# Expert layers with the two weight halves in one wide matmul, cleaning on VectorE, and the first routing rows loaded after the border

## What was changed

The high and the low half of the second layer's weights lie side by side, and the second layer takes two matmuls for each pair instead of three: one of 512 columns (high hidden by both weight halves, into two halves of a PSUM bank) and one of 256 (low hidden by high weights); DVE adds the two PSUM halves. A result tile now fills a bank, so the first layer has three slots instead of four. Scaling by the probability moves from ACT to DVE. ACT normalises the next rows after the block's eight ReLU pairs and not amid them. Next weights are cut by ACT (high) and DVE (low) in another order. Blocks of two tiles gather two. The last block finishes tile by tile. In the routing stage the first four groups are loaded and measured behind the border, not before it. In the edge stage ACT handles the last chunk after the aggregation of the step, and two loads are issued ahead of the wait for that chunk's stores.

```diff
+            next_receivers(STEPS - 1)
+            next_embedding(STEPS)
             for a in range(2):
                 sp.wait_ge(x1_out[(NC - 1) % RING][a], 16 * ((NC - 1) // RING + 1))
             sp.sem_inc(stored, 1)
-            next_receivers(STEPS - 1)
-            for g in range(STEPS, EG):
+            next_receivers(STEPS)
+            for g in range(STEPS + 1, EG):
                 next_embedding(g)
                 next_receivers(g)
             constants.wait(sp)
             sp.wait_ge(writes_in, 16)
-            for g in range(early.U):
-                early.load(sp, g)
...
-                if 2 * n - 2 < STEPS:
+                if 2 * n - 2 <= STEPS:
...
-                if STEPS <= g + 7 < EG:
+                if STEPS < g + 7 < EG:
...
-                if g + 1 == STEPS:
-                    add_own_rows(2 * g + 1)
-                    store_rows(NC - 1, 1)
...
                 if g + 1 < STEPS:
                     add_own_rows(2 * g + 1)
                 rows_by_direction(g + 1, (2, 3))
+                if g + 1 == STEPS:
+                    add_own_rows(2 * g + 1)
                 take_upd(g - 1)
+            store_rows(NC - 1, 1)
...
                         node_coefs(BATCH[NC - 1])
                     messages(g)
                 for n in range(EG):
+                    if coefs_step(n) == g:
+                        edge_coefs(n)
+                for n in range(EG):
                     if statistics_step(n) == g:
                         edge_statistics(n)
-                for n in range(EG):
-                    if coefs_step(n) == g:
-                        edge_coefs(n)
 
             def statistics_step(n):
-                return (n - 3) // 2 if n < STEPS else n - 6
+                if n >= SLOTS:
+                    return n - 5
+                return (n - 3) // 2 if n <= STEPS else n - 6
...
-            for g in range(early.U):
-                early.statistics(nc, v, g, early.stats)
...
         @block.sync
         def _(sp):
-            for g in range(U, NG):
-                sp.wait_ge(turned, g - U + 1)
-                sp.wait_ge(stats_ready, g - U + 1)
-                early.load(sp, g)
+            for g in range(NG):
+                if g >= U:
+                    sp.wait_ge(turned, g - U + 1)
+                    sp.wait_ge(stats_ready, g - U + 1)
+                if g % U == 0:
+                    needed = sp.value_load(writes.of_rows[0:1, g + U - 1:g + U], min_val=64,
+                                           max_val=32 * EG + 64)
+                    for h in range(2):
+                        sp.wait_ge(writes.scattered[h], needed)
+                        sp.sem_inc(spare_sp, 1)
+                sp.dma_start(rows[:, g % U], x1_v[g]).then_inc(rows_in[g % U], 16)
...
-            nc.vector.tensor_copy(stats[:, :U * GT], early.stats[:]).then_inc(stats_ready, U)
...
+            statistics(0)
             for g in range(NG):
-                if U <= g + 1 < NG:
-                    early.statistics(nc, v, g + 1, stats).then_inc(stats_ready, 1)
+                if g + 1 < NG:
+                    statistics(g + 1)
                 turned_half(g)
...
         self.b2_row = io["b2"]
@@ -1426,25 +1430,25 @@
...
-    def cut(self, n):
-        return slice(n * self.CUT, (n + 1) * self.CUT)
+    def raw_cut(self, n):
+        raw = self.raw[:, n * self.CUT:(n + 1) * self.CUT]
+        return raw if n < self.W1 // self.CUT else raw.rearrange("p (f c) -> p f c", c=D)
+
...
-        nc.scalar.copy(self.hi[s][:, self.cut(n)], self.raw[:, self.cut(n)]).then_inc(self.hi_ready, 1)
+        nc.scalar.copy(self.half_cut(s, n, 0), self.raw_cut(n)).then_inc(self.hi_ready, 1)
...
-    def split_own(self, nc, engine, tensor_tensor, e, s, n, highs):
-        engine.wait_ge(self.raw_in[n * self.CUT // self.W1], 16 * e + 16)
-        nc.vector.tensor_copy(self.hi[s][:, self.cut(n)], self.raw[:, self.cut(n)]).then_inc(self.hi_own, 1)
-        engine.wait_ge(self.hi_own, highs)
...
-        ps_y = ps("f_ps_y", [P, 4, D])
+        ps_y = ps("f_ps_y", [P, BT, 2, D])
...
+            for e in range(NEXP):
+                if e + 1 < NEXP:
+                    sp.wait_ge(hi_ready, CUTS * (e + 1))
+                    sp.wait_ge(lo_ready, CUTS * (e + 1))
+                    weights.load(sp, e + 1)
+                start, wide, end = bounds(sp, e)
+                if e == 0:
+                    with sp.Fori(1, end) as b:
+                        sp.wait_ge(gathered, 64 * b)
+                        sp.sem_inc(spare_sp, 1)
+                        sp.wait_ge(gathered_third, 32 * b)
+                        sp.sem_inc(rows_in, 1)
+                else:
+                    with sp.Fori(start, wide) as b:
+                        sp.wait_ge(gathered, 64 * b)
...
+            def gather(b, tiles):
                 pool.wait_ge(idx_ready, b)
                 pool.sem_inc(spare_pool, 1)
-                for i in range(BT):
-                    gathers.rows(nc, idx_now, i).then_inc(gathered, 16)
-                    gathers.stats(nc, idx_now, i).then_inc(gathered, 16)
+                for i in range(tiles):
+                    landed = gathered if i < 2 else gathered_third
+                    gathers.rows(nc, idx_now, i).then_inc(landed, 16)
+                    gathers.stats(nc, idx_now, i).then_inc(landed, 16)
+
+            def step(b, tiles):
...
+            gather(1, BT)
+            for e in range(NEXP):
+                start, wide, end = bounds(pool, e)
+                if e == 0:
+                    with pool.Fori(2, end) as b:
+                        step(b, BT)
+                else:
+                    with pool.Fori(start, wide) as b:
+                        step(b, 2)
+                    with pool.Fori(wide, end) as b:
+                        step(b, BT)
+            last = last_bound(pool)
+            add_rows(last - 2)
...
-            pool.wait_ge(gathered, 32 * BT * blocks)
+                pool.wait_ge(clean_tile_ready, i + 1)
+                add_tile(put_end, clean_end, i).then_inc(written, 16)
+            pool.wait_ge(written, 16 * BT * last + (32 * BT + 16))
...
-                act.wait_ge(gathered, 32 * BT * b)
+                act.wait_ge(rows_in, b)
...
-            def scale_rows(b):
-                act.wait_ge(y_sum_ready, b + 2)
-                act.wait_ge(prob_ready, b + 2)
-                act.wait_ge(parts_ready, 3 * b + 6)
-                act.wait_ge(clean_ready, b + 2)
-                act.sem_inc(spare_act, 1)
-                for i in range(BT):
-                    ins = nc.scalar.activation(y_all[:, i], y_sum[:, i], ACT.Copy, scale=prob[:, i:i + 1])
-                ins.then_inc(y_all_ready, 1)
-
...
             def step(e, b, n, split=None):
+                if split is not None:
+                    for c in range(AHEAD):
+                        weights.split_high(nc, act, e + 1, split, c)
                 for f in range(KF):
                     relu(e, b, f, n)
-                    if f == 1:
-                        scale_rows(b - 1)
-                    if f == 3:
-                        act.wait_ge(turned, b + 1)
-                        act.sem_inc(spare_act, 1)
-                        normalise(b + 1)
-                        act.wait_ge(prob_ready, b + 2)
-                        act.sem_inc(spare_act, 1)
-                        keep_prob()
-                    if split is not None and f >= KF - BY_ACT:
-                        weights.split_high(nc, act, e + 1, split, f - (KF - BY_ACT))
+                act.wait_ge(turned, b + 1)
...
                 take_high(b + 1)
+                if split is not None:
+                    for c in range(AHEAD, CUTS):
+                        weights.split_high(nc, act, e + 1, split, c)
...
             def up(b, s, f, tiles):
-                pe.wait_ge(h_taken, KF * b + (f + 1))
+                pe.wait_ge(h_taken, KF * b + (f + 1 if f >= SLOTS else SLOTS))
...
-            def down(b, s, j, tiles):
+            def hidden_ready(b, j):
                 pe.wait_ge(h_taken, KF * b + (2 * j + 2 + SLOTS))
                 pe.wait_ge(h_lo_ready, KJ * b + (j + 3))
-                for i in range(tiles):
-                    for f in (2 * j, 2 * j + 1):
-                        w = slice(W1 + f * D, W1 + (f + 1) * D)
-                        for n, (x, weights) in enumerate(((h_hi, w_hi), (h_hi, w_lo), (h_lo, w_hi))):
-                            ins = nc.tensor.matmul(ps_y[:, i], x[:, f, i * P:(i + 1) * P], weights[s][:, w],
-                                                   start=i != 1 and f == 0 and n == 0,
-                                                   stop=f == KF - 1 and n == 2 and i > 0)
+
+            def down(s, j, i):
+                for f in (2 * j, 2 * j + 1):
+                    w = w_down[s][f // HALF]
+                    nc.tensor.matmul(ps_y[:, i], h_hi[:, f, i * P:(i + 1) * P], w[:, f % HALF],
+                                     start=f == 0, stop=False)
```

(181 more changed lines are left out.)

123 lines of the change are left out of this document (60 added, 63 removed).

## The program it belongs to

```python
# edge stage: 10000 edges, messages added into 20000 rows of 256
x = x + gnn(layernorm(x), edge_attr_3, edge_attr_8, ...)
# routing: one of 8 experts for each row; expert stage: two layers, 256 -> 1024 -> 256
h = layernorm(x)
probs = softmax(h @ gate_w + gate_b)
idx = argmax(probs)                        # kept while the expert has room (3125 rows)
hmid = relu(einsum('ecd,edf->ecf', buf, w1) + b1)
ybuf = einsum('ecf,efd->ecd', hmid, w2) + b2
y = nan_to_num(ybuf[idx, pos] * prob * kept, posinf=1e4, neginf=-1e4)
x = x + y
```

## Baseline

| | |
|---|---|
| time, median of 3 (range) | 1412.29 us (1410.97 to 1415.54) |
| profiled execution, its own time and its span | 1410.77 us, 1408.9 us |
| busy share of the span | PE 86%, PEld 76%, DVE 71%, ACT 68%, POOL 72% |
| 700 to 1000 us (expert stage) | PE busy 297.5 of 300 us, granted clock 1.00 |
| chain that ended last | PE 57% of the span: second layer L1729 28%, first layer L1717 26% |
| routing rows, loads of 512 KB | 40, median 4.1 us from issue to landing |

### Profiler output for the unedited kernel

One profiled execution on the slowest core, in us unless ns is written; L12 is line 12 of the kernel. 1 busy time (PEld: TensorE's weight loads), 2 busy tenths in 40 slices (PEclk: granted clock), 3 DMA queues, 4 the chain that ended last, 5 costly groups with the idle time before them and its releaser, 6 DMA issues.

```text
span 1408.9 us, 26705 instructions
## 1 busy us (share of the span) xinstructions
PE 1213.6 (86%) x7869; PEld 1067.7 (76%) x7870; DVE 1001.1 (71%) x2059; ACT 954.3 (68%) x2127; POOL 1015.8 (72%) x913
## 2 busy tenths in 40 slices
PE   2487578887998147999999999999999999999995
PEld 0244345555555137999999999999999999999995
DVE  7999998987898976657657555755755575556754
ACT  4789898885666256666667666766766776656673
POOL 7788878887788016767768767777776777678874
PEclk9977778999999588999999999999999999999998
DMA  9888996456776003433435323433423353333333
GB/s 336 235 269 280 289 213 163 70 85 110 218 219 225 9 8 98 109 45 46 109 46 114 50 45 46 109 47 50 109 45 45 49 114 47 45 46 53 54 54 40
DMA packets 131809, 153.01 MB, mean 109 GB/s; under 512 B 17218, under 2 KB 118658, under 8 KB 131606
## 3 DMA queue, kind: packets, MB, share of 16 engines
q0 software_dynamic: 51328, 64.07, 29.0%
q1 hardware_dynamic: 58758, 66.60, 14.7%
q10 hardware_dynamic: 21648, 21.49, 4.5%
HBM read 98.30 MB, written 53.81 MB: 108 GB/s over the span
## 4 chain that ended last, share of the span: by engine, by line
PE 57%; issue 2%; ACT 1%; POOL 1%; DMA 1%; DVE 1%; ACTq 0%; POOLq 0%; DVEq 0%
PE f_ps_y L1729 28%; PE f_ps_h L1717 26%; PE f_ps_x L1707 2%; DMA sg<-stat_rows,idx_now 1%; ACT y_all L1667 0%; ACT h_hi L1656 0%; ACT h_all L1657 0%; POOL xg L1462 0%; POOL sg L1468 0%; ACT f_xn L1641 0%; POOL out L1601 0%; DVE clean_end L1844 0%; DVE clean_end L1843 0%; ACT f_xn L1618 0%; DVE y_sum L1824 0%
## 5 line engine op out<-in xcount | busy, mean ns | idle before, releaser
L1656 ACT ACTIVATE h_hi<-f_ps_h,c_b 128x384 fp32r<-128x384 f32 (+1 forms) x416 | 236.4, 568 | 267.1 <-PE f_ps_h L1717 267.1
L1767 DVE TENSOR_TENSOR h_lo<-h_all,h_hi 128x768 fp32r<-128x768 f32 (+1 forms) x208 | 184.4, 886 | 258.3 <-ACT h_all L1657 257.1
L1729 PE MATMUL f_ps_y<-w_hi,h_hi 128*128 128x256 f32 x1136 | 325.4, 286 | 0.0
L1729 PE MATMUL f_ps_y<-w_hi,h_lo 128*128 128x256 f32 x1136 | 320.6, 282 | 0.0
L1729 PE MATMUL f_ps_y<-w_lo,h_hi 128*128 128x256 f32 x1136 | 319.1, 281 | 0.0
L1579 POOL DMA_INDIRECT out<-clean,put_now x156 | 255.8, 1640 | 56.7 <-issue 47.3
L1462 POOL DMA_INDIRECT xg<-out,idx_now x156 | 187.2, 1200 | 129.3 <-issue 120.6
L1717 PE MATMUL f_ps_h<-x_hi,w_hi 128*128 128x384 f32 (+1 forms) x832 | 271.3, 326 | 9.3 <-issue 3.4
L1717 PE MATMUL f_ps_h<-x_lo,w_hi 128*128 128x384 f32 (+1 forms) x832 | 268.6, 323 | 0.0
L1717 PE MATMUL f_ps_h<-x_hi,w_lo 128*128 128x384 f32 (+1 forms) x832 | 268.5, 323 | 0.0
L1657 ACT ACTIVATE h_all<-f_ps_h,c_b 128x384 f32<-128x384 f32 (+1 forms) x416 | 237.6, 571 | 0.0
(11 more groups left out here) (245 smaller groups left out, 2260.8 us busy)
## 6 DMA issues: line engine op xcount, KB each, us to landing
shared<-out SPq DMA_DIRECT2D x40, 512.0 KB, 4.1
w_raw<-in_w SPq DMA_DIRECT2D x16, 1024.0 KB, 7.1
xin<-in_x SPq DMA_DIRECT2D x24, 512.0 KB, 7.2
out<-xin ACTq DMA_DIRECT2D x24, 512.0 KB, 5.5
shared<-in_x SPq DMA_DIRECT2D x16, 512.0 KB, 5.4
out<-shared ACTq DMA_DIRECT2D x16, 512.0 KB, 5.2
dst_row<-in_dst SPq DMA_DIRECT2D x20, 256.0 KB, 4.8
xg<-out,idx_now POOLq DMA_INDIRECT x156
```

The costliest lines, as they stand in the source:

```text
L1656: nc.scalar.activation(h_hi[:, f, :n * P], ps_h[:, f % SLOTS, :n * P], ACT.Relu, bias=b1[:, e, f:f + 1])
L1729: ins = nc.tensor.matmul(ps_y[:, i], x[:, f, i * P:(i + 1) * P], weights[s][:, w], start=i != 1 and f == 0 and n == 0, stop=f == KF - 1 an ...
L1767: tt(h_lo[:, pair, :n * P], h_all[j % 2][:, :, :n * P], h_hi[:, pair, :n * P].bitcast(F32), ALU.subtract).then_inc(h_lo_ready, 1)
```

## Expected

TensorE was taken to bound the expert stage, through the distance between matmul starts. The terms -15 +4 -5 -3 +6 summed to about -13 us, giving 1399 us, with a range of 1390 to 1408.

## On the chip

| | before | after |
|---|---|---|
| time, median (range) | 1412.28 us (1409.40 to 1416.48), 14 runs | 1407.62 us (1404.72 to 1413.80), 14 runs |
| profiled execution, its own time and its span | 1410.77 and 1408.9 us | 1409.27 and 1407.4 us |

The account below looks back on a forecast made before the run.

Parts of the forecast that it names:

- All the rest of the change: Everything but the merge: +4 us two-tile blocks, -5 us end, -3 us edge stage, +6 us border.
- Merging two matmuls of 256 columns into one of 512: Expert stage, second layer: one matmul of three dropped, columns kept; 1136 times 13 ns saves 15 us.
- Two-tile blocks are held by late normalising: Expert stage: rows normalised only after the last ReLU delay the turn, 0.3 us for each of 14 blocks, 4 us.
- The edge stage gives 3 us: Edge stage: VectorE idles 5.6 us where ScalarE handles the last chunk first; 3 us of it should go.
- The loads behind the border cost 6 us: Routing stage: group 0 lands some 4.5 us behind the border, group 4 is measured at 369 instead of 363.35.
- The end gives 5 us: After the last matmul: only one tile left behind it, so 5 us less of the 8.5 before the last write.
- The strongest way to a slower kernel: ScalarE, late with three slots, stalls TensorE 0.6 us in 52 blocks, 31 us: 1430 us; slower by over 0.3%: 0.06.

## Looking back

### Why the prediction was right in direction and wrong in size

**The outcome.** The kernel became 4.7 us faster (1412.28 to 1407.62 us), not 13. The ratio is 0.9964. In the profiles the expert stage is 6.4 us shorter up to its last block, and the end 3.5 us, against 6.4 us lost behind the border. The main cause is the wide matmul, and it is worth 5 us: with three matmuls a pair put back and all else of the change kept, the kernel took 1413.54 us beside 1414.25 for the kernel before (ratio 0.9999). All the rest of the change, forecast to cost 2 us in sum, nets nothing within the measurement, so the miss lies in this one term: 5 us where 15 were forecast.

**Merging two matmuls of 256 columns into one of 512 saves 13 ns for each of 1136 pairs, 15 us in all: this is the term that failed.** The pair takes 350 ns instead of 360, so 10 ns and 11.4 us at most. And the kernel could not keep that, since undoing the merge cost only 5 us. The three-tile blocks became 7.7 us shorter; of that, 4.5 us (7 times 0.64) came from a stop of PE at the passage to the next expert, which vanished with the merge. That was not foreseen, and it was hardly a gain: the two-tile block behind the passage took 13.0 us where it had taken 12.4 with the stop ahead of it, so 3.9 us of it came back as a wait for ACT. In the other two-tile blocks the merge gained nothing (77.5 us against 77.3), because ACT sets the end of the turn there. In the three-tile blocks the pace of the first layer took part of the gain back: 8.48 us instead of 8.33 in 22 of 37, with the rest of such a block 0.03 us longer too, 4 us in all. What sets that pace stays open. With three matmuls a pair it showed in one to four blocks of an execution, with two in 3, 22, 27 and 29; whether the merge brings it about is not shown, and the expert does not decide it, since others had it when the same kernel was profiled again.

**Two-tile blocks are held by late normalising, 0.3 us for each of 14, 4 us.** The mechanism was right and the size too small. PE waited 7.5 us for it (2.4 before), and when ACT normalised after the sixth ReLU pair in these blocks, they shrank from 13.0 to 12.3 us and the stage by 8.4 us; the kernel took 1401.65 us, ratio 0.9892. The forecast let the ReLUs end 1 us after the first layer; they ended 1.7 us after it in the blocks behind an expert's passage and 1.3 in most others. It also left out the gather: GpSimd fetches the next rows only when those before are normalised, and in four two-tile blocks ACT stood 0.9 to 1.1 us more until they had landed. With the merge gaining nothing in them, the 13 two-tile blocks behind the first grew by 2.6 us. This wait and the lost gain of the merge are in part the same time: with three matmuls put back the same 13 blocks took 4.1 us less.

**The edge stage gives 3 us.** DVE's stop of 5.6 us did go, and ACT's last copy ended 2.1 us earlier. But the border (the start of the routing stage) waits for POOL as well, which scatters with only 0.30 us between two instructions; when its last scatter ends late, the next stage starts 7.68 us after it (four of seven profiled executions). It was so before the change, where ACT's last copy had ended 1.0 us ahead of the border; in the executions in which that copy came last, the next stage began 0.3 us after it, so only some 0.7 us were to be had there (an estimate from these two). The prediction read the border from DVE and PE and did not look at POOL. With the new order alone the kernel took 1411.18 us, ratio 0.9988 (0.9974 to 1.0002): the time does not exclude the 3 us, but the order in which the engines ended the stage speaks against them.

**The loads behind the border cost 6 us.** Right: border to expert stage grew by 6.4 us, and shrank by 6.2 when they were put back ahead of it, with which the kernel took 1398.87 us, ratio 0.9907.

**The end gives 5 us.** Too much: from the last matmul to the last scatter it was 2.7 us less, 8.5 to 5.8, and 3.5 us from the start of the last block to the end. The prediction followed the cleaning of the last block tile by tile. What stands ahead of the last scatter is POOL's row of six, 1.9 us each, which begins when DVE has cleaned the block before the last (1391.1 us after, 1392.0 before).

**The strongest way to a slower kernel, ScalarE late with three slots, 0.6 us in each block**, did not show: PE waited 1.7 us for a ReLU between 560 and 1395 us in all, and 2.7 before the change.

In sum, in the two profiled executions: +2.0 at the border, +6.4, -6.4 and -3.5 give -1.5 us. Without the border's shift, which is within its drift from one execution to the next, that is -3.5, inside the interval of the measured 4.7 (3.1 to 7.1).

### What to carry to other kernels

When a shorter matmul stream meets a wait of another engine, the gain ends there: before shortening PE's work, look for the blocks in which the other engines have the least room (here the two-tile ones) and move their late work forward first. A stop that vanishes is a gain only if the engine that releases the next step is ready too. Time the stage's end by the last of all engines, the one that issues indirect DMAs included, since an engine that pauses only 0.30 us between its instructions is full, whatever its busy share over the span. A load moved behind a barrier cost here its landing plus the refilling of the ring, 6 us.

### What the runs showed that was not expected

- The first layer's matmuls of 384 columns start 173.5 ns apart in some blocks and 176.7 in others (8.33 or 8.48 us for 48), at full granted clock, in stretches of several blocks that change from one execution to the next. With three matmuls a pair it appeared in one to four blocks of an execution, with two in long stretches in three executions of four and in 3 blocks in the fourth.
- Here a matmul's distance was not quite its columns plus one constant: 120 ns for 256 columns and 230 for the 512 paired with them, where the line through 256 and 384 columns (an estimate from their 120 and 173.5 ns) gives 227.
- POOL's first instruction of the next stage came 7.68 us after the end of its last scatter in each of the four executions in which it was last (354.8, 356.4, 357.7 and 361.9 us), and the border drifted from 354.0 to 362.3 us with it, with the same or nearly the same code.
- At the passage between experts PE stood 0.48 us with "issue" as the releaser, 7 times, with three matmuls a pair (before the change and with the merge undone), and not at all with two.
